# Carried values of linear attention in 64x64 array tiles, with kv moved ahead of the FFN product

**Profiler page.** The page is one execution under the profiler, slowest core; times in us unless marked ns, Lnnn a source line. Parts: engine busy times, 40 slices in busy tenths (PEclk is TensorE's granted clock), DMA queues, the critical chain, the costliest instruction groups (busy, mean ns, idle before and its releaser), DMA issues.

```text
span 2197.2 us, 62349 instructions
## 1 busy us (share of the span) xinstructions
PE 2152.9 (98%) x24658; PEld 1272.4 (58%) x24658; DVE 1648.2 (75%) x3146; ACT 1082.3 (49%) x1847; POOL 1054.4 (48%) x994
## 2 busy tenths in 40 slices
PE   5999999999999999999999999999999999999998
PEld 3655566555566555565555665555665556655555
DVE  7777777877777777777777777777777777777775
ACT  4554544554445545444545455554445444455543
POOL 5444455444454444554444544445544445544454
PEclk8999999999999999999999999999999999999999
DMA  3111111111102111112111021211111110111111
GB/s 121 41 60 59 38 31 46 58 58 46 50 20 58 58 58 38 37 41 58 58 50 46 20 58 58 58 38 40 37 58 58 53 43 20 58 58 58 38 39 40
DMA packets 59786, 107.67 MB, mean 49 GB/s; under 512 B 7792, under 2 KB 7920, under 8 KB 59760
## 3 DMA queue, kind: packets, MB, share of 16 engines
q1 hardware_dynamic: 59760, 107.30, 16.2%
HBM read 72.68 MB, written 34.60 MB: 49 GB/s over the span
## 4 chain that ended last, share of the span: by engine, by line
PE 89%; DVE 7%; issue 2%; ACT 1%; DMA 0%; DVEq 0%; POOL 0%; POOLq 0%; ACTq 0%
PE ps_r L790 38%; PE ps_o L790 16%; PE ps_o L972 5%; PE ps_y L944 5%; PE ps_y L925 5%; PE ps_r L910 5%; PE ps_y L790 4%; PE ps_r L755 3%; PE ps_t L934 2%; PE ps_t L958 2%; PE ps_y L833 2%; DVE u_pair L658 1%; DVE stats L536 1%; DVE u_abs L665 1%; PE ps_r L849 1%
## 5 line engine op out<-in xcount | busy, mean ns | idle before, releaser
L332 POOL TENSOR_TENSOR u_round<-u_pair 128x256 f32<-128x256 f32 x256 | 180.8, 728 | 398.0 <-DVE u_pair L658 396.1
L455 ACT ACTIVATE phi_e<-ps_r,g_neg 128x512 f32<-128x512 f32 x256 | 175.9, 687 | 370.9 <-PE ps_r L790 366.4
L702 DVE TENSOR_TENSOR a_sb<-ps_r,causal 128x512 f32<-128x512 f32 x512 | 317.5, 682 | 37.6 <-PE ps_r L910 37.6
L339 POOL TENSOR_TENSOR o_sb<-both,xb 128x512 f32<-128x512 f32 x128 | 162.1, 1266 | 338.4 <-DVE both L550 338.4
L370 POOL TENSOR_TENSOR s_diag<-s_sum,head_block 128x512 f32<-128x512 f32 x128 | 177.2, 1384 | 218.5 <-DVE s_sum L723 218.5
L630 DVE SCALAR_TENSOR_TENSOR phi_k<-phi_e,phi_scale,phi_z 128x512 f32<-128x512 f32 x128 | 161.9, 1265 | 127.6 <-ACT phi_e L460 127.6
L517 ACT ACTIVATE ffn<-ps_o,tok_scale 128x512 f32<-128x512 f32 x128 | 88.1, 688 | 297.9 <-PE ps_o L972 151.0
L385 POOL TENSOR_TENSOR y_lo<-y_sb,y_hi 128x512 f16<-128x512 f32 x128 | 148.3, 1158 | 124.3 <-ACT y_hi L504 124.3
L639 DVE TENSOR_TENSOR_SCAN z_cum<-phi_k,z_carry 128x512 f32<-128x512 f32 x128 | 195.9, 1530 | 8.1 <-DVE phi_k L630 0.5
L457 ACT ACTIVATE phi_z<-ps_r,phi_scale,g_qk 128x512 f32<-128x512 f32 x256 | 197.2, 770 | 0.0
L790 PE MATMUL ps_r<-xt_hi,wk_hi 128*128 128x512 f16 x512 | 194.1, 379 | 2.0 <-DVE wp_lo L601 2.0
(11 more groups left out here) (192 smaller groups left out, 4588.7 us busy)
## 6 DMA issues: line engine op xcount, KB each, us to landing
x_in<-in_L_attn_x_dram SPq DMA_DIRECT2D x32, 1024.0 KB, 6.8
z_cum<-den_rows SPq DMA_DIRECT2D x128, 256.0 KB, 5.0
out_dram<-o_sb SPq DMA_DIRECT2D x32, 1024.0 KB, 5.2
phi_q<-in_L_attn_Wq_dram SPq DMA_DIRECT2D x1, 1024.0 KB, 7.0
phi_k<-in_L_attn_Wk_dram SPq DMA_DIRECT2D x1, 1024.0 KB, 9.2
z_cum<-in_L_attn_Wv_dram SPq DMA_DIRECT2D x1, 1024.0 KB, 11.4
v_tok<-in_L_attn_Wp_dram SPq DMA_DIRECT2D x1, 1024.0 KB, 13.5
a_sb<-in_L_ffn_weight_dram SPq DMA_DIRECT2D x1, 1024.0 KB, 14.4
```

The costliest lines, as they stand in the source:

```text
L332: pool.tensor_tensor(u_round[:, t, half * (E // 2):(half + 1) * (E // 2)].rearrange("p (b n) -> p b n", b=2), u_pair[:, t % 2, 0, :, :], u ...
L339: pool.tensor_tensor(o_sb[:, t, :], both[:, 0, :], xb[:, t, :], ALU.add).then_inc(o_ready, 1)
L455: act.activation(phi_e[:, m % 2, :], ps_p[m % 2], ACT.Relu, scale=g_neg[:, w:w + 1]).then_inc(parts, 1)
L702: dve.tensor_tensor(a_sb[:, m, :].rearrange("p (h n) -> p h n", h=HPB), ps_r[:, :, m * CHUNK:(m + 1) * CHUNK], causal[:, :].unsqueeze(1).b ...
```

**Old kernel.**

- median of three runs: 2200.48 us (2199.99 to 2201.25)
- profiled execution, its own time: 2198.96 us
- its span in the profile: 2197.2 us
- TensorE busy: 2152.9 us, 98%
- VectorE / ScalarE / GpSimd busy: 75% / 49% / 48%
- chain that ended last: TensorE 89%, VectorE 7%
- mean granted TensorE clock: 0.996

**Computes.**

```python
phi_q, phi_k = elu(q) + 1, elu(k) + 1            # q, k, v = xn @ Wq.T, Wk.T, Wv.T
kv = einsum('bhncd,bhnce->bhnde', phi_k, vh)     # state of each chunk
S_prev = cumsum of kv over the chunks before     # carried state
A = tril(einsum('bhncd,bhnsd->bhncs', phi_q, phi_k))
num = einsum('bhncs,bhnse->bhnce', A, vh) + einsum('bhncd,bhnde->bhnce', phi_q, S_prev)
y = num / (A.sum(-1) + phi_q . Z_prev + eps)     # Z_prev: the same for sums of phi_k
attention = y @ Wp.T + bp
xq = round(xh / scale) * scale                   # xh = xn @ Hadamard, 4 bits a token
ffn = xq @ ternary(weight).T
```

**Patch.** The carried state is laid out as pairs of two heads, a block of 64 rows by 64 columns for each pair, and the carried product of a tile is eight products on 64x64 array tiles instead of four on the full array. The two row halves of the array write to two PSUM banks, and the two column halves to two partition halves. So a tile's numerators fill half of both banks of `ps_y` rather than the whole of one, and the carried product waits for the divide of the tile before it. `key_values` stands ahead of the FFN product. The rows of y come out in another order of heads; Wp's columns and the denominators are sorted to match, Wp once, by eight GpSimd copies in the prologue. The fourth V projection goes to `ps_o`.

```diff
-        s_diag = sb("s_diag", [P, 2, E], F32)
+        s_diag = sb("s_diag", [P, 2, KC * PAIR], F32)
...
-        ps_v, ps_u = [ps_p[2], ps_p[3], ps_y[0][:], ps_y[1][:]], [ps_o, ps_p[0], ps_o, ps_t]
+        ps_v, ps_u = [ps_p[2], ps_p[3], ps_y[0], ps_o[:]], [ps_o, ps_p[0], ps_o, ps_t]
...
+            pool.wait_ge(w_loaded[3], 16)
+            for c in range(KC):
+                for b in range(2):
+                    half = slice(b * (E // 2), (b + 1) * (E // 2))
+                    pool.tensor_copy(wp_paired[:, c, half].rearrange("p (r q n) -> p r q n", r=2, q=2),
+                                     raw[3][:, c, half].rearrange("p (q r n) -> p r q n", r=2, q=2)).then_inc(wp_sorted, 1)
...
-                        s_diag[:, j % 2, :].rearrange("p (c h n) -> p c h n", c=KC, h=HPB),
+                        s_diag[:, j % 2, :].rearrange("p (c h n) -> p c h n", c=KC, h=2),
...
-                    dve.tensor_tensor(y_sb[:, 0, :].rearrange("p (c n) -> p c n", c=KC),
-                                      ps_y[j % 2][:].rearrange("p (c n) -> p c n", c=KC),
-                                      den_inv[:, :, cols(j)], ALU.mult).then_inc(y_ready, 1)
+                    dve.tensor_tensor(y_sb[:, 0, :].rearrange("p (b r n) -> p b r n", b=2, r=2),
+                                      ps_yy[:, :, 0:2 * P].rearrange("p r (b n) -> p b r n", b=2),
+                                      den_inv[:, :, cols(j)].rearrange("p (b r) n -> p b r n", b=2),
+                                      ALU.mult).then_inc(y_ready, 1)
...
                 def carried_values(j):
 
+                    pe.wait_ge(had_done, 1)
                     pe.wait_ge(sdiag_ready, TILES * i + j + 1)
                     if j == 0:
                         pe.wait_ge(v_ready, TILES * i + 3)
-                    elif j == 1:
-                        pe.wait_ge(v_ready, TILES * (i + 1))
+                        pe.wait_ge(den_ready, i + 1)
                     else:
-                        pe.wait_ge(y_ready, TILES * i + j - 1)
-                    for m in range(KC):
-                        mc = slice(m * P, (m + 1) * P)
-                        pe.matmul(ps_y[j % 2][:, mc], s_diag[:, j % 2, mc], phi_q[:, m, cols(j)],
-                                  start=(m == 0), stop=False, skip_group_check=True)
+                        pe.wait_ge(y_ready, TILES * i + j)
+                    for b in range(2):
+                        for r in range(2):
+                            for q in range(2):
+                                m, rows = 2 * b + q, slice(r * PAIR, (r + 1) * PAIR)
+                                pe.matmul(ps_yy[q * PAIR:(q + 1) * PAIR, r, b * P:(b + 1) * P],
+                                          s_diag[rows, j % 2, m * PAIR:(m + 1) * PAIR], phi_q[rows, m, cols(j)],
+                                          start=(b == 0), stop=False, skip_group_check=True)
...
                 def chunk_values(j):
-                    for m in range(KC):
-                        pe.wait_ge(a_ready, KC * (TILES * i + j) + m + 1)
-                        for h in range(HPB):
-                            rows = slice(h * HEAD_DIM, (h + 1) * HEAD_DIM)
-                            mm = pe.matmul(ps_y[j % 2][rows, m * P:(m + 1) * P],
+                    for b in range(2):
+                        pe.wait_ge(a_ready, KC * (TILES * i + j) + 2 * b + 2)
+                        for r in range(2):
+                            for q in range(2):
+                                for h in (2 * r, 2 * r + 1):
+                                    m, to = 2 * b + q, q * PAIR + h % 2 * HEAD_DIM
+                                    mm = pe.matmul(ps_yy[to:to + HEAD_DIM, r, b * P:(b + 1) * P],
...
                     carried_values(j)
 
-                    pe.wait_ge(qt_ready, TILES * i + j + 1)
-                    if j == 1:
+                    key_values(j)
+                    if j == 0:
+                        pe.wait_ge(v_ready, TILES * (i + 1))
+                    elif j == 1:
                         pe.wait_ge(ffn_drained, TILES * i + 1)
-                    elif j:
+                    else:
                         pe.wait_ge(both_ready, TILES * i + j - 1)
                     for k in range(KC):
                         mm = pe.matmul(ps_o[:], qt[:, j % 2, cols(k)], tern_t[:, k, :],
                                        start=(k == 0), stop=(k == KC - 1))
                     mm.then_inc(ffn_full, 1)
-                    key_values(j)
```

More of the change, by code:

```diff
@@ L34 @@
 HPB = P // HEAD_DIM
+PAIR = 2 * HEAD_DIM
 CHUNK = 128
@@ L72, in layer_kernel @@
         causal = sb("causal", [P, P], F32)
-        head_block = sb("head_block", [P, P], F32)
+        pair_block = sb("pair_block", [P, PAIR], F32)
         signs = sb("signs", [P, P], F32)
@@ L152, in layer_kernel @@
         tern_neg = xb[:, :, :]
+        wp_paired = k_tok[:, :, :]
         ws_diag = u_pair[:, 0, :, :, :].rearrange("p a b n -> p (a b) n")
@@ L159, in layer_kernel @@
         ps_r = ctx.enter_context(nc.psum_tensor("ps_r", [P, HPB, E], F32))
-        ps_y = [bank("ps_y0"), bank("ps_y1")]
+        ps_yy = ctx.enter_context(nc.psum_tensor("ps_y", [P, 2, E], F32))
+        ps_y = [ps_yy[:, 0, :], ps_yy[:, 1, :]]
         ps_t, ps_o = bank("ps_t"), bank("ps_o")
@@ L164, in layer_kernel @@
         ps_tern, ps_k = [ps_t[:], ps_p[3]], [ps_p[1], ps_p[2], ps_p[3], ps_p[0]]
-        ps_w = [ps_y[0][:], ps_y[1][:], ps_o[:], ps_t[:]]
-        ps_v, ps_u = [ps_p[2], ps_p[3], ps_y[0][:], ps_y[1][:]], [ps_o, ps_p[0], ps_o, ps_t]
+        ps_w = [ps_y[0], ps_y[1], ps_o[:], ps_t[:]]
+        ps_v, ps_u = [ps_p[2], ps_p[3], ps_y[0], ps_o[:]], [ps_o, ps_p[0], ps_o, ps_t]
         def pairs(ps):
@@ L183, in layer_kernel @@
         had_done = sem("had_done")
+        wp_sorted = sem("wp_sorted")
         x_loaded = sem("x_loaded")
@@ L274, in step @@
                 sp.wait_ge(inv_stored, 16 * (i + 1))
-                for h in range(HPB):
-                    sp.dma_start(den_inv[h * HEAD_DIM:(h + 1) * HEAD_DIM, :, :],
-                                 den_rows[h:KC * HPB:HPB, :].unsqueeze(0).broadcast_to([HEAD_DIM, KC, GROUP])
+                by_place = den_rows.rearrange("(c b g) n -> c b g n", c=2, b=2)
+                for quarter in range(HPB):
+                    sp.dma_start(den_inv[quarter * HEAD_DIM:(quarter + 1) * HEAD_DIM, :, :],
+                                 by_place[quarter // 2, :, quarter % 2 * 2:quarter % 2 * 2 + 2, :]
+                                 .rearrange("b p n -> b (p n)").unsqueeze(0).broadcast_to([HEAD_DIM, 2, 2 * GROUP])
                                  ).then_inc(inv_loaded, 16)
@@ L287, in _ @@
             pool.memset(ones[:], 1.0).then_inc(const_pool, 1)
-            pool.memset(head_block[:], 0.0).then_inc(const_pool, 1)
+            pool.memset(pair_block[:], 0.0).then_inc(const_pool, 1)
             pool.memset(den_sel[:], 0.0).then_inc(sel_ready, 1)
@@ L296, in _ @@
                 pool.wait_ge(const_pool, 5 + h)
-                pool.memset(head_block[rows, rows], 1.0).then_inc(const_pool, 1)
+                pool.memset(pair_block[rows, h % 2 * HEAD_DIM:(h % 2 + 1) * HEAD_DIM], 1.0).then_inc(const_pool, 1)
                 pool.wait_ge(sel_ready, 1 + h)
-                first_col = h * DEN_PARTS
+                first_col = (h % 2 * 2 + h // 2) * DEN_PARTS
                 pool.memset(den_sel[rows, first_col:first_col + (DEN_PARTS - 1) * (HEAD_DIM + 1) + 1:HEAD_DIM + 1],
@@ L370, in block_state @@
                     pool.tensor_tensor(
-                        s_diag[:, j % 2, :].rearrange("p (c h n) -> p c h n", c=KC, h=HPB),
-                        s_sum[:, :, :].unsqueeze(2).broadcast_to([P, KC, HPB, HEAD_DIM]),
-                        head_block[:, :].rearrange("p (h n) -> p h n", h=HPB).unsqueeze(1)
-                        .broadcast_to([P, KC, HPB, HEAD_DIM]), ALU.mult).then_inc(sdiag_ready, 1)
+                        s_diag[:, j % 2, :].rearrange("p (c h n) -> p c h n", c=KC, h=2),
+                        s_sum[:, :, :].unsqueeze(2).broadcast_to([P, KC, 2, HEAD_DIM]),
+                        pair_block[:, :].rearrange("p (h n) -> p h n", h=2).unsqueeze(1)
+                        .broadcast_to([P, KC, 2, HEAD_DIM]), ALU.mult).then_inc(sdiag_ready, 1)
                 block_state(0)
@@ L472, in step @@
                     act.wait_ge(wsr_full, 1)
-                    act.activation(ws_row[:], ps_y[1][:], ACT.Copy).then_inc(wsr_done, 1)
+                    act.activation(ws_row[:], ps_y[1], ACT.Copy).then_inc(wsr_done, 1)
                 wait(act, y_full, TILES * i)
@@ L764, in _ @@
                 pe.wait_ge(w_loaded[w], 16)
+                if w == 3:
+                    pe.wait_ge(wp_sorted, 2 * KC)
+                source = wp_paired if w == 3 else raw[w]
                 for k in range(KC):
@@ L767, in _ @@
                     for c in range(KC):
```

(22 more changed lines are left out.)

**Estimate beforehand.** TensorE was taken to bound the loop over a group's four tiles. Gains of 0.25 + 0 + 0.28 + 0.3 = 0.83 us times 32 groups give 27 us, less 1 us allowed: 2200.5 - 26, about 2174 us, between 2158 and 2188.

**Effect.** New time over old: 0.986, so faster.

The changed kernel takes 2170.02 us, median of four runs (2168.62 to 2170.78), against 2200.48 us; the ratio is 0.986 with a 95% interval of 0.9847 to 0.9872. The profiled execution has a span of 2166.8 us against 2197.2, 30.4 us less.

A forecast was written before the change was run, and what follows sets the result against it.

The forecast's parts named there:

- a shorter carried product can't move the FFN product's start: Third tile: the FFN product starts just after VectorE's addition frees ps_o, so only kv moves into the gap before it.
- 64x64 tiles overlap: Carried product: sixteen passes, four at a time, were to take about half of what one full product takes.
- The way to a slower kernel that was feared most: Carried product: tiles do not overlap, 1.8 us instead of 0.9 in 128 tiles, time near 2300 us; slower 0.06.
- First tile: FFN product of a group's first tile: waits for ScalarE to drain v out of ps_o, leaving a gain of 0.25 us.
- Second tile: kv, now first, needs qt and starts when the FFN product did; gain about nothing.
- Fourth tile: Same wait for VectorE's addition as in the third tile; gain given as 0.3 us a group.
- the same as the third: Third tile: 0.28 us of kv go into the gap in front of the FFN product.
- Prologue: Before the loop: sorting Wp on GpSimd hides behind the other weights; 1 us allowed.
- The new wait of the carried product for the divide of the tile before: Carried product in each tile: its new wait for the divide is met early.

**Why the prediction was right, and which of its terms were off.**

The forecast was 2174 us, between 2158 and 2188; measured were 2170.0. The gain forecast was 26 us, the measured one 30.5. Below, the carried product is `carried_values`, kv is `key_values`, the chunk product is `chunk_values`, and the first to fourth tile are those of a group of four, of which there are 32.

**The main cause: the shorter carried product opens a gap in front of a wait, and kv fills it.** In the third and fourth tile of a group the FFN product may not start before VectorE has added the output out of the bank it writes: it started 1.10 us after the carried product before, and 1.01 us after it with 64x64 tiles alone. On the full array the carried product takes 0.90 us of that and on 64x64 tiles 0.60. The 64x64 tiles alone, with kv behind the FFN product, brought 3.7 us (2197.4 against 2201.1) and nothing in these two tiles: TensorE sat idle 0.34 us in each of them, 21.6 us in all. kv in front alone brought nothing in sum (2202.5, ratio 1.0008): the third tile stayed at 7.29 us, as kv found no gap, the first two got longer by 0.19 and 0.11 us, and the fourth got shorter by 0.25. Together they bring 30.5 us. That it is this wait was shown by taking it away: with the tiles, kv still behind, and the FFN product of those two tiles in another bank, the kernel took 2173.0 us. The first tile shows the same on a smaller scale: with the tiles alone TensorE sat idle there for 0.18 us, until ScalarE had drained v out of the bank; with kv in that gap the tile takes 7.24 us instead of 7.37.

**That a shorter carried product can't move the FFN product's start** in the third tile was forecast from VectorE's addition, which ended just before that start. It held: in the changed kernel the FFN product starts 1.30 us after the last pass of the output projection, against 1.32 before. With the FFN product of the third and fourth tile in another bank, and so without the wait, but on the full array and in the old order, the distance from the carried product fell from 1.10 to 0.90 us and the time to 2187.8 us.

**That 64x64 tiles overlap**, forecast from the score product, whose 32-row tiles run side by side, was right: sixteen passes take 0.60 us to the next start, eight full ones 0.90. The way to a slower kernel that was feared most, sixteen passes one after another in 1.8 us, did not come about. But 0.60 is two thirds of 0.90, where about half was forecast: the changes of array shape were left out. The pass that follows a V pass starts 0.21 us after it on the full array and 0.31 us on 64x64 tiles; the timelines of before and of the changed kernel, the last V pass and the carried product of the first tile:

```profile
1223.18 0.38 PE L790 MATMUL ps_y<-wv_hi,xt_lo 128*128 128x512 f16 x1
1223.39 1.05 PE L925 MATMUL ps_y<-phi_q,s_diag 128*128 128x128 f32 x8
```

```profile
1207.57 0.38 PE L807 MATMUL ps_o<-wv_hi,xt_lo 128*128 128x512 f16 x1
1207.88 0.67 PE L945 MATMUL ps_y<-phi_q,s_diag 64*64 64x128 f32 x16
```

On the full array the weights of the carried product are loaded from 1223.18 on, beside the last V pass, and on 64x64 tiles only from 1207.88 on, with the product itself. Likewise kv takes 0.28 us to the next start in front of the chunk product, which is on the same shape, and 0.39 us in front of the FFN product. The Trainium skill, "TensorEngine Tiling (Array Packing)", Key Properties, says that changing the tiling mode drains the engine. The trace agrees, with about 0.1 us at each of these changes of shape. kv in front on the full array puts two such changes more into the first tile, which got 0.19 us longer by it.

**The terms of the sum that were mis-sized**, per group:

- First tile: the FFN product was to wait for ScalarE to drain v out of the bank, which was estimated to leave 0.25 us; measured 0.09. The drain of v is not what ends last: it ends at 1208.58 and the FFN product starts at 1208.87. The carried product starts 0.1 us later behind the V passes, and carried product and kv take 0.60 + 0.39 us in front of the FFN product, which was 0.89 away before.
- Second tile: kv was to wait for qt, ScalarE's copy of the transposed activations, and so to start when the FFN product did, with no gain; measured 0.09. kv does wait for qt (it starts 0.06 us after ScalarE's end). But before, the FFN product came 0.24 us after qt's end, as it stood behind the carried product, which took 1.00 us here and had itself started just after GpSimd had spread the state (1226.60 + 1.27):

```profile
1226.60 1.27 POOL L370 TENSOR_TENSOR s_diag<-s_sum,head_block 128x512 f32<-128x512 f32 x1 [5.85 <-DVE s_sum L723]
...
1227.93 1.16 PE L925 MATMUL ps_y<-phi_q,s_diag 128*128 128x128 f32 x8
```

  The spread is now half the size, 0.73 us, and ends at 1211.73, before the transposes start (1211.95). So kv starts 2.19 us after the scores, where the FFN product had started 2.38 after them; about 0.1 of these 0.19 us goes on kv's change of shape to the FFN product. How much of it is the spread's and how much the shorter product's, no run separates.
- Fourth tile: given the same as the third, 0.3 us; measured 0.53. kv in 32-column tiles stood between the FFN product and the transposes of x for the next group, both on the full array, so that moving it takes two changes of shape off the way behind the FFN product as well. With kv in front alone this tile already gained 0.25 us. Before, FFN product to kv to transposes to chunk product:

```profile
1243.51 1.02 PE L972 MATMUL ps_o<-tern_t,qt 128*128 128x512 f16 x4
1244.46 0.46 PE L934 MATMUL ps_t<-v_tok,k_tok 128*32 128x32 f32 x32
...
1244.85 1.09 PE L755 MATMUL ps_r<-ident,xn 128*128 128x128 f32 x8
...
1245.87 1.08 PE L944 MATMUL ps_y<-a_sb,v_tok 128*32 128x128 f32 x32
```

In the changed kernel, the same stretch:

```profile
1227.41 1.04 PE L997 MATMUL ps_o<-tern_t,qt 128*128 128x512 f16 x4
1228.28 1.04 PE L769 MATMUL ps_r<-ident,xn 128*128 128x128 f32 x8
1229.25 1.08 PE L967 MATMUL ps_y<-a_sb,v_tok 128*32 128x128 f32 x32
```

kv cost 0.39 us there, and the FFN product's way to the next start falls from 0.95 to 0.87 us.

- Prologue: sorting Wp on GpSimd was to hide behind the other weights, with 1 us allowed; the first K pass starts 1.9 us later. The copies do end early, at 26.13 us, and Wp's transposes start at 37.68. What was missed is that VectorE's instructions beside the copies get longer, by 1.3 us in all; see the last section. Another 0.4 us lie ahead of the copies: GpSimd's maximum over the weights starts at 22.99 us instead of 22.60.

So the gains of the four tiles differed from the forecast by -0.16, +0.09, +0.02 and +0.23 us a group, and the prologue cost 0.9 us more than was allowed. That the time came within 4 us of the forecast is in part luck, as these partly cancel.

The new wait of the carried product for the divide of the tile before was met early, as forecast: in the second tile the divide ends at 1211.83 and the product starts at 1212.28, where the transposes let it.

**What to carry to other kernels.**

Before making a piece of work shorter, look at what the next piece waits for: if that wait ends later than the work, the saving is worth only what can be moved into the gap, and it is worth moving it in the same change (alone the two parts gave 3.7 us and nothing in sum, together 30.5). Test each half alone, tile by tile, as a sum of nothing can hide a gain and a loss, and take the suspected wait away by another bank: that tells a bound by work from a bound by a wait, which a busy share of 98% does not. Count the changes of array shape too, here about 0.1 us each.

**What the runs showed that was not expected.**

Beside GpSimd's copies some of VectorE's small instructions took longer. During the eight copies that sort Wp, VectorE computes the weight scales, on which ScalarE and then every weight wait. From the first of these to the last it is 1.58 us before (23.02 to 24.60) and 2.85 us in the changed kernel. Timeline of the changed kernel:

```profile
23.27 2.86 POOL L356 COPY k_tok<-v_tok 128x256 f32<-128x256 f32 x8
23.42 0.34 DVE L585 TENSOR_SCALAR w_abs<-w_pow 128x4 f32<-128x4 f32 x1
...
24.13 0.18 DVE L590 RECIPROCAL w_abs<-w_pow 128x4 f32<-128x4 f32 x1
24.35 0.44 DVE L592 TENSOR_SCALAR w_inv<-w_abs 128x4 f32<-128x4 f32 x1
...
26.27 0.15 DVE L606 SCALAR_TENSOR_TENSOR eps_scaled<-phi_scale 128x1 f32<-128x1 f32 x1
```

and of the kernel before:

```profile
23.43 0.18 DVE L577 RECIPROCAL w_abs<-w_pow 128x4 f32<-128x4 f32 x1
23.64 0.17 DVE L579 TENSOR_SCALAR w_inv<-w_abs 128x4 f32<-128x4 f32 x1
```

A tensor_scalar of four elements a partition goes from 0.17 to 0.44 us, while the reciprocal stays at 0.18. The kernels with only kv moved and with only the bank changed, both without the sort, have 1.57 us for this stretch; the two other kernels with 64x64 tiles, which sort, have 2.86 and 2.84. The first K pass starts at 40.62, 40.85 and 41.48 us in the three kernels without the sort and at 42.50, 42.48 and 41.97 in the three with it, 1.3 us later on average. No run moved the copies elsewhere, so that they are the cause rests on these six traces. The Trainium skill, "SBUF — State Buffer", Who interferes with whom, has tensor_scalar and copies on VectorE among those that can take a port pair that is shared with GpSimd, for a whole instruction. The trace agrees, as one copy lasts 2.86 / 8 = 0.36 us and no instruction grew by more than 0.3.
